# Two cross-attention layers on eight cores: main attention by head pair and query half, context keys folded into the query weights

## The chip, the cores and the metric

One Trainium2 chip; the kernel runs on 8 of its cores. Each core works on one of eight independent batch elements and exchanges nothing with the others. The metric is the device time in microseconds (us) of the slowest core.

## The reference, cut to what matters

Inputs of one batch element: x (256 queries x 160) and ctx (1601 rows x 96). The first layer is a gated attention over the first 32 rows of ctx (two sets of 16 tokens, 20 heads of 8), followed by an output projection and a residual. The second layer has 8 heads of 20 and an attention of its own for the last 4 rows of ctx, `ca`:

```python
query = h @ Wq                       # h: 256 x 160, output of layer 0
hs = mha(query, enc @ Wk, enc @ Wv)  # enc: the first 1597 rows of ctx, 8 heads
ca_q1 = einsum('btc,th->bch', ca, Wq_ca)[:, indices, :]   # 96 rows, repeated to 256
ca_q2 = mha(ca_q1, h, h) @ Wq
ca_hs2 = mha(ca_q2, ca @ Wk_ca, ca @ Wv_ca)
out = (hs + ca_hs2) @ Wout + b_out + h
```

`mha` scales the scores by 1/sqrt(20) and takes a softmax over the keys.

## The kernel before, in words

Every engine has its own program, and all go through one list of steps, the string `ORDER`; each engine picks the steps in which it has a part (its dictionary `do`). Nothing reorders them afterwards. Engines wait for one another by semaphores. SP issues most DMAs from one queue, in the order in which they are written.

Layer 0 runs first, interleaved with the projection of the keys (`ring:k`, L427) and values of the main attention. Keys and queries are kept as three bf16 parts, and six products of parts are stacked in the partitions of `ka` and `qa` (122 rows: two of row maxima, six times 20). The parts are computed in `kp` and `qp` with another layout. SP moves them: 18 DMAs `ka<-kp` (`move`, L354) for head pairs 0 and 1, then `qscr<-qp`, `qa<-qscr`, and later, through memory, six `ka<-kscr` (`load3`, L362) for pairs 2 and 3.

The main attention has four head pairs (`PAIRS`). The row maximum of each head and query comes first, from an own computation of the scores with the queries in the partitions: 32 steps `max:n`, eight for a pair (`SLOTS`). A step is two times four bf16 matmuls (`mm4`: four groups of 32 columns of the array) into the bank pair `sx`, and one VectorE reduction (L1017). `max:8` is the first of pair 1 and waits for `ka_loaded[1]`. After the eighth step of a pair VectorE makes the negated maximum in two bf16 parts (`pair_max`), TensorE turns it (`max_rows`), and ScalarE copies it to the first rows of `qa`, so that the scores come out with it subtracted.

Then, for head pair p and key tile t (13 tiles of 128 keys, the last of 61), `scores(p, t)` makes 128 keys x (2 heads x 256 queries) in one PSUM bank: eight bf16 matmuls with 32 weight columns and 256 streamed columns. ScalarE takes the exponential of the 128 x 512 tile into `pr` (a ring of 12). `values(p, i)` multiplies two key tiles with the values: four fp32 matmuls of 256 streamed columns into four column groups of `U`; the trace records each fp32 matmul twice, in two passes. The last pair is in two query halves of 128 columns, `U` and a part of `sx`, so that its projection can start by halves (`last`, `project`).

The `ca` chain is spread between these steps: `ca_scores`, `ca_turn` (transposes into `U`), `ca_first`, `ca_second` (its product with Wq), `ca_scores2` (full-array matmuls with the block-diagonal keys `k2b`), `ca_repeat`, `join`. The keys and values of the four rows (`ring:cak`) and the product of their values with the output weights (`ring:vw`) use the two `ring` banks in which the key projection and, later, the scores are made (`USES`). `M` is one bank for small products, handed on from step to step (`m_free`). `collect`, `turn_z` and `join` normalise the finished pairs and project them.

## Time and profile before

| what | value |
|---|---|
| three timed runs | 83.42, 84.23, 84.34 us (median 84.23) |
| the profiled execution | 83.54 us |
| its spans, first to last instruction | 80.7 to 81.8 us, slowest core 5 |
| TensorE busy (core 5) | 76.1 us, 93% of the span, 1445 matmuls |
| VectorE, ScalarE, GpSimd busy | 54.1, 54.4, 19.1 us |
| moved by DMA | 7.17 MB |

The times are those of whole executions; the profile's times count from the first instruction of a core, and 83.54 - 81.8 = 1.74 us lie around the span. In the profile PE is a matmul, PEld a weight load of TensorE; every matmul has one.
### The profile page before, as it was taken

What the parts mean: (1) busy time and instruction counts of PE and PEld (TensorE: products, weight loads), DVE (VectorE), ACT (ScalarE), POOL (GpSimd) and SP (SyncE); (2) the same over time, 40 slices, a digit from 0 to 9 for tenths busy, and PEclk for the clock granted to TensorE, in tenths of its full rate; (3) what the DMA queues carried; (4) which work ended last, traced back from release to release, by engine and by line L of the source; (5) the groups of instructions that cost most, each with busy time, mean ns of one, the idle gap of its engine ahead of it and who ended that gap; (6) DMA issues with size and microseconds to landing.
All of it is one profiled execution on the core that took longest, in us unless ns stands there. A gap on an engine that the chain in (4) does not pass through costs nothing.

```text
span 81.8 us, 3388 instructions; the slowest of 8 cores (80.7 to 81.8 us)
## 1 busy us (share of the span) xinstructions
PE 76.1 (93%) x1445; PEld 54.9 (67%) x1445; DVE 54.1 (66%) x111; ACT 54.4 (67%) x118; POOL 19.1 (23%) x36
## 2 busy tenths in 40 slices
PE   6989997999999899999999998999999999999930
PEld 2359674699766565756686775877667776879810
DVE  0015899997539999979786778489998950102080
ACT  0701297696822447539998797499999989999400
POOL 7244899309350001273800000000000000000000
PEclk9999999999999999999999999999999999999999
DMA  0799985953236668602453640000000000000002
GB/s 6 99 216 210 181 292 74 330 159 99 64 94 175 152 157 187 151 26 79 93 144 91 172 115 6 8 0 8 0 0 8 0 8 0 8 0 8 0 16 68
DMA packets 5556, 7.17 MB, mean 88 GB/s; under 512 B 978, under 2 KB 4422, under 8 KB 5542
## 3 DMA queue, kind: packets, MB, share of 16 engines
q1 hardware_dynamic: 5062, 6.68, 32.1%
q10 hardware_dynamic: 480, 0.28, 2.0%
q8 instruction: 11, 0.18, 0.9%
q14 instruction: 3, 0.02, 0.1%
HBM read 3.86 MB, written 0.74 MB: 56 GB/s over the span
## 4 chain that ended last, share of the span: by engine, by line
PE 76%; DVE 13%; DMA 5%; issue 2%; ACTq 0%; DVEq 0%
PE sx L400 21%; PE U L400 18%; PE ring L400 18%; PE M L400 14%; DMA wk<-w 5%; DVE e L932 3%; PE U L410 3%; DVE mx L1017 2%; DVE o L1084 2%; PE sx L410 1%; DVE kr L932 1%; DVE m0x L952 1%; DVE d L962 1%; DVE hT L986 1%; DVE qp L932 1%
## 5 line engine op out<-in xcount | busy, mean ns | idle before, releaser
L1017 DVE TENSOR_REDUCE mx<-sx 128x1 f32<-128x800 f32 (+1 forms) x32 | 30.3, 982 | 4.1 <-PE sx L400 4.0
L782 ACT ACTIVATE pr<-ring 128x512 f32<-128x512 f32 (+1 forms) x46 | 26.2, 598 | 3.5 <-PE ring L400 2.5
L400 PE MATMUL ring<-qa,ka 122*32 122x256 bf16 (+1 forms) x352 | 19.6, 273 | 0.2
L400 PE MATMUL sx<-ka,qa 122*32 122x400 bf16 (+1 forms) x256 | 17.1, 334 | 0.0
L400 PE MATMUL U<-pr,v 128*32 128x256 f32 (+1 forms) x208 | 16.7, 355 | 0.4 <-issue 0.4
L400 PEld LDWEIGHTS ring<-qa,ka 122*32 122x32 bf16 (+1 forms) x352 | 10.7, 95 | 5.2 <-ACT pr L782 1.6
L400 PEld LDWEIGHTS sx<-ka,qa 122*32 122x32 bf16 x256 | 7.3, 96 | 2.6 <-issue 0.8
L400 PEld LDWEIGHTS U<-pr,v 128*32 128x32 f32 x208 | 7.7, 110 | 1.4 <-issue 0.8
L1127 POOL TENSOR_TENSOR kp<-kr,kp 128x400 bf16<-128x400 f32 x4 | 4.5, 1152 | 3.3 <-ACT kp L782 3.3
L782 ACT ACTIVATE pc<-M,cm 128x256 f32<-128x256 f32 x6 | 2.8, 470 | 3.6 <-DVE cm L1035 3.6
L400 PE MATMUL M<-const-bfloat16-1.0 128*128 128x512 bf16 (+1 forms) x11 | 4.1, 420 | 0.0
L400 PE MATMUL ring<-cT,wk 96*128 96x400 f32 (+1 forms) x16 | 4.1, 505 | 0.0
L400 PE MATMUL U<-const-bfloat16-1.0 128*128 128x512 bf16 x6 | 3.2, 538 | 0.8 <-PEq L1255 0.8
L1127 POOL TENSOR_TENSOR pc<-pc,crec 128x512 f32<-128x512 f32 x3 | 3.1, 1040 | 3.2 <-DVE crec L1040 3.2
L1089 DVE TENSOR_REDUCE sev<-cT 96x1 f32<-96x16 f32 x1 | 0.2, 166 | 5.2 <-DMA wk<-w 5.2
L782 ACT ACTIVATE pr<-sx 128x512 f32<-128x512 f32 x6 | 3.5, 608 | 0.0
L1062 DVE RECIPROCAL rec<-M 128x4 f32<-128x4 f32 x3 | 0.5, 177 | 4.5 <-PE M L400 4.5
L782 ACT ACTIVATE qa<-M 2x512 bf16<-2x512 f32 (+1 forms) x5 | 2.7, 543 | 1.0 <-PE M L400 0.9
L400 PE MATMUL M<-hT,caqb 128*32 128x256 f32 x48 | 3.2, 382 | 0.0
L782 ACT ACTIVATE e<-e 128x320 f32<-128x320 f32 (+1 forms) x3 | 1.7, 557 | 2.2 <-DVE e L932 2.1
L400 PE MATMUL sx<-pr,v 128*32 128x128 f32 x52 | 3.1, 274 | 0.0
L782 ACT ACT_TABLE_LOAD x1 | 1.3, 1283 | 2.6 <-issue 2.6
(156 smaller groups left out, 130.6 us busy)
## 6 DMA issues: line engine op xcount, KB each, us to landing
ka<-kp SPq DMA_DIRECT2D x6, 250.0 KB
ka<-kp SPq DMA_DIRECT2D x12, 62.5 KB
ka<-kscr SPq DMA_DIRECT2D x6, 125.0 KB
lt<-late SPq DMA_DIRECT2D x1, 502.0 KB, 6.4
...
```

The lines of the kernel that those rows point to most:

```text
L400: return nc.tensor.matmul(o, lhs, rhs, start=start, stop=stop)
L410: return nc.tensor.transpose(o, i, ident)
L782: return nc.scalar.activation(o, i, func, **kw)
L932: return nc.vector.tensor_tensor(o, a, b, op)
L952: nc.vector.reduce_max(m0x[:, t, g], groups(bank), AX.X).then_inc(m0_ready, 1)
L962: nc.vector.reduce_sum(d0[:, t, g], groups(e0[:, t, w]), AX.X).then_inc(d0_summed, 1)
L986: last = nc.vector.scalar_tensor_tensor(out=hT[:, g, qt[t]], in0=h_bank[t][:, g * P:(g + 1) * P], scalar=E("b0p")[:, g:g + 1], in1=hT[:, g ...
L1017: nc.vector.tensor_reduce(mx[:, p, half, 2 * t + h % 2:2 * t + h % 2 + 1], both, AX.XY, ALU.max)\
L1062: nc.vector.reciprocal(rec[:, p], o[:, :, :, D1]).then_inc(rec_ready, 1)
L1084: nc.vector.scalar_tensor_tensor(out=o1[:, t, :], in0=project_bank(t, j)[:, HP * (1 - j):HP * (1 - j) + D], scalar=rec[:, FIRST, t, j:j + ...
L1089: nc.vector.reduce_sum(sev[:, :], cT[:, 0:T0], AX.X).then_inc(sev_ready, 1)
L1127: return nc.gpsimd.tensor_tensor(o, a, b, op)
```

## The change

The unit of the main phase is a block b: head pair b // 2, query half b % 2 (eight blocks). `scores(b, i)` makes two key tiles x two heads x 128 queries, again 128 x 512 in a bank, now with 16 matmuls of 128 streamed columns. In the seventh unit of a block the 61 keys of the last tile, padded to 64 (the ones row of `ka` is zero for the pads), stand for one head in partitions 0 to 63 and for the other in 64 to 127, so that this unit is four matmuls and an exponential of 128 x 128. `values(b, i)` follows with four fp32 matmuls of 128 streamed columns, 64 in the last unit. Each block has four steps of maxima and a `max_rows` of its own; from the third block on the two bf16 parts of the maximum are made on GpSimd (`top`).

In the `ca` chain `ca_second` goes. `ca_weights` multiplies the keys of the four rows with a second, transposed copy of Wq (`wqt`, 256 KB, one more DMA of the SP queue) beforehand, and `ca_scores2` takes the result. `ca_keys` and `ca_weights` use `M` in place of the ring; `ca_turn` uses `M` in place of `U`. The small full-array products are in column groups (`mm4`). The list of steps is new: `ca_weights` and `ca_first` stand later, three score units stand ahead of `max:8`, and the last block's halves are finished one after the other, with `project:0` and `project:1` at the end.

```diff
@@ -41,9 +42,11 @@
 SLOTS = 8
 HALF = ((0, 400, 400), (799, 1198, 399))
 NP = 12
-QUADS = (KT + 1) // 2
-WHOLE = 5
-WARM = 12
+UNITS = (KT + 1) // 2
+BLOCKS = QT * PAIRS
+BSLOTS = SLOTS // QT
+EARLY_TOPS = 2
+WARM = 11
 
 EARLY = dict(mask_q=HGR, mask_h=HG, mask_v=PAD, b0p=G, logits=3, ident=P)
 MASKS = sum(n for name, n in EARLY.items() if name != "ident")
...
             sp.dma_start(wqca[:, :], wqcaw).then_inc(caq_loaded, 16)
             sp.dma_start(can[:, :], ca_n).then_inc(caq_loaded, 16)
             sp.dma_start(wca[:, :], wcaw).then_inc(ca_loaded, 16)
             sp.dma_start(lt[:, :], late).then_inc(late_loaded, 16)
+            sp.dma_start(wqt[:, :, :, :], wqtw).then_inc(wqt_loaded, 16)
 
             def move(a, ready, done, heads, w):
 
...
+            def ca_weights():
+
+                pe.wait_ge(kv2_ready, 1)
+                pe.wait_ge(late_loaded, 16)
+                pe.wait_ge(wqt_loaded, 16)
+                pe.wait_ge(*m_free("ca_weights"))
+                for g in range(G):
+                    mm4(M[:, 0:D], v2b[:, g, :], lt[:, OL["wo1"]][:, g * D:(g + 1) * D], g == 0, g == G - 1)
+                for a in range(G):
+                    for g in range(G):
+                        at = D + (a * G + g) * HG * NCA
+                        last = mm4(M[:, at:at + HG * NCA], wqt[:, g, a, :], k2b[:, g].rearrange("p h t -> p (h t)"))
+                last.then_inc(vw_full, 1)
...
-            def max_rows(p):
-
-                pe.wait_ge(mp_ready, p + 1)
-                pe.wait_ge(*m_free("max_rows", p))
-                for h in range(HP):
-                    for t in range(QT):
-                        last = mm(M[0:MR, (QT * h + t) * P:(QT * h + t + 1) * P], mp[:, p, 2 * t + h, :], identb[:, :])
+            def max_rows(b):
+
+                p, t = divmod(b, QT)
+                pe.wait_ge(mp_ready, b + 1)
+                pe.wait_ge(*m_free("max_rows", b))
+                for j in range(HP):
+                    last = mm(M[0:MR, j * P:(j + 1) * P], mp[:, b, j, :], identb[:, :])
                 last.then_inc(mt_full, 1)
 
-            def scores(p, t):
-
-                n = p * KT + t
-                if t == 0:
-                    pe.wait_ge(mrow_ready, p + 1)
+            def scores(b, i):
+
+                p, t = divmod(b, QT)
+                n, k = b * UNITS + i, (b - BLOCKS + 1) * UNITS + i
+                if i == 0:
+                    pe.wait_ge(mrow_ready, b + 1)
                 if n < 2:
 
                     before, j = USES[n - 2]
                     pe.wait_ge(use_read[before], j + 1)
-                elif n < (PAIRS - 1) * KT + 2:
+                elif k < 2:
                     pe.wait_ge(exp_done, n - 1)
-                elif n < (PAIRS - 1) * KT + 4:
+                elif k == 2:
                     pe.wait_ge(sx_read, PAIRS * SLOTS)
                 else:
-                    pe.wait_ge(exp_done, n - 3)
-                rows = P if t < KT - 1 else LAST
-                for i in range(HP):
-                    last = mm4(score_bank(n)[0:rows, i * S:(i + 1) * S], ka[:, HP * p + i, t * P:t * P + rows],
-                              qa[:, HP * p + i, :])
+                    pe.wait_ge(exp_done, n - 2)
+                for c in range(2 if i < UNITS - 1 else 1):
+                    for j in range(HP):
+                        h, key = HP * p + j, (2 * i + c) * P
+                        if i < UNITS - 1:
+                            at = (HP * c + j) * P
+                            last = mm4(score_bank(n)[:, at:at + P], ka[:, h, key:key + P], qa[:, h, qt[t]])
+                        else:
+
+                            last = mm4(score_bank(n)[j * HK:(j + 1) * HK, 0:P], ka[:, h, key:KW], qa[:, h, qt[t]])
                 last.then_inc(st_full, 1)
 
-            def values(p, i):
-
-                tiles = range(2 * i, min(2 * i + 2, KT))
...
+            def values(b, i):
+
+                p, t = divmod(b, QT)
+                n, bank = b * UNITS + i, value_bank(b)
                 if i == 0:
-                    if p == 0:
+                    if b == 0:
                         pe.wait_ge(v_read, 5)
-                        pe.wait_ge(ct_read, 3)
-                    else:
+                        pe.wait_ge(hn_ready, 1)
+                    elif t == 0:
                         pe.wait_ge(u_read, p)
-                    if p == FIRST:
+                    elif b == BLOCKS - 1:
                         pe.wait_ge(sx_read, PAIRS * SLOTS)
-                pe.wait_ge(exp_done, p * KT + tiles[-1] + 1)
-                for q in range(QT if p == FIRST else 1):
-                    bank, cols = (last_bank(q), qt[q]) if p == FIRST else (U[:, 0:S], slice(0, S))
-                    for t in tiles:
-                        for j in range(HP):
-                            at = (HP * j + t % 2) * PAD
-                            last = mm(bank[at:at + PAD, :], v[:, t, HP * p + j, :],
-                                      pr[:, (p * KT + t) % NP, j * S + cols.start:j * S + cols.stop], t < 2, t >= KT - 2)
+                pe.wait_ge(exp_done, n + 1)
+                for c in range(2):
+                    for j in range(HP):
+                        group, weights = bank[(HP * j + c) * PAD:(HP * j + c + 1) * PAD], v[:, min(2 * i + c, KT - 1), HP * p + j, :]
+                        if i < UNITS - 1:
+                            at = (HP * c + j) * P
+                            last = mm(group, weights, pr[:, n % NP, at:at + P], i == 0, False)
+                        else:
+
+                            part = slice(c * HK, (c + 1) * HK)
+                            last = mm(group[:, part], weights, pr[:, n % NP, part], False, True)
                 last.then_inc(pv_done, 1)
-
...
-            def ca_second():
-
+            def ca_scores2():
                 pe.wait_ge(c1_read, 1)
-                pe.wait_ge(*m_free("ca_second"))
-                for g in range(G):
-                    for a in range(G):
-                        last = mm4(M[:, g * NC2:(g + 1) * NC2], wq[:, a, g, :], c1T[:, a, :], a == 0, a == G - 1)
-                last.then_inc(c2_full, 1)
-
-            def ca_scores2():
-                pe.wait_ge(c2_read, 1)
+                pe.wait_ge(vw_read, 1)
                 pe.wait_ge(*m_free("ca_scores2"))
-                for g in range(G):
-                    last = mm(M[0:NC2, g * HG * NCA:(g + 1) * HG * NCA], c2T[:, g, :],
-                              k2b[:, g, :, :].rearrange("p h t -> p (h t)"))
+                for a in range(G):
+                    last = mm4(M[0:NC2, 0:H1 * NCA], c1T[:, a, :], kw[:, a, :], a == 0, a == G - 1)
                 last.then_inc(sc_full, 1)
 
             def ca_repeat():
@@ -730,7 +745,7 @@
                 pe.wait_ge(zt_read, 1)
                 pe.wait_ge(*m_free("join"))
                 for t in range(QT):
-                    mm4(M[:, t * D:(t + 1) * D], p2e[:, qt[t]], vw[:, :], True, False)
+                    mm4(M[:, t * D:(t + 1) * D], p2e[:, qt[t]], vw, True, False)
...
-
-                dve.wait_ge(sx_read, SLOTS * (p + 1))
-                nc.vector.tensor_reduce(nm[:, :], mx[:, p, :, :].rearrange("p a b -> p b a"), AX.X, ALU.max, negate=True)\
-                    .then_inc(max_chain, 1)
-                dve.wait_ge(max_chain, 2 * p + 1)
-                nc.vector.tensor_copy(mp[:, p, :, 0], nm[:, :]).then_inc(max_chain, 1)
-                dve.wait_ge(max_chain, 2 * p + 2)
-                tt(mp[:, p, :, 1], nm[:, :], mp[:, p, :, 0], sub).then_inc(mp_ready, 1)
+            def top(b):
+
+                dve.wait_ge(sx_read, BSLOTS * (b + 1))
+                nc.vector.tensor_reduce(nm[:, b], mx[:, b].rearrange("p a b -> p b a"), AX.X, ALU.max, negate=True)\
+                    .then_inc(nm_ready, 1)
+                if b < EARLY_TOPS:
+                    dve.wait_ge(nm_ready, b + 1)
+                    nc.vector.tensor_copy(mp[:, b, :, 0], nm[:, b]).then_inc(max_chain, 1)
+                    dve.wait_ge(max_chain, b + 1)
+                    tt(mp[:, b, :, 1], nm[:, b], mp[:, b, :, 0], sub).then_inc(mp_ready, 1)
 
             def max_step(n):
...
+            def top(b):
+
+                pool.wait_ge(nm_ready, b + 1)
+                nc.gpsimd.tensor_copy(mp[:, b, :, 0], nm[:, b]).then_inc(max_chain, 1)
+                pool.wait_ge(max_chain, b + 1)
+                tt(mp[:, b, :, 1], nm[:, b], mp[:, b, :, 0], sub).then_inc(mp_ready, 1)
 
...
                           hn[:, t, :].rearrange("p (h d) -> p h d", d=PAD)[:, :, 0:D1],
                           lt[:, OL["b1n"]].rearrange("p (h d) -> p h d", d=D1), add)
             last.then_inc(res_ready, 1)
+            for b in range(EARLY_TOPS, BLOCKS):
+                top(b)
 
```

Three places show how the instructions stand. First TensorE in the middle of the main phase (before: pairs 0 and 1, the maxima of pair 2). `ring` is a bank of scores, `U` collects values, `sx` has the maxima, `M<-wca,p2w` is `ca_repeat`, `M<-identb,mp` is `max_rows`, `M<-cT,wca` is `ca_keys`; 32x256 are weight columns and streamed columns of one matmul, "x8" their number. Before:

```order
L400 MATMUL ring1<-qa,ka 32x256 x8
L400 MATMUL ring0<-qa,ka 32x256 x8
L400 MATMUL sx0<-ka,qa 32x399 x8
L400 MATMUL U<-pr,v 32x256 x4
L400 MATMUL ring1<-qa,ka 32x256 x8
L400 MATMUL U<-pr,v 32x256 x4
L400 MATMUL ring0<-qa,ka 32x256 x8
L400 MATMUL sx1<-ka,qa 32x400 x8
L400 MATMUL ring1<-qa,ka 32x256 x8
L400 MATMUL M<-wca,p2w 32x256 x4
```

After, at the same maxima:

```order
L413 MATMUL M<-identb,mp 2x128 x2
L413 MATMUL ring0<-qa,ka 32x128 x16
L413 MATMUL U<-pr,v 32x128 x8
L413 MATMUL ring1<-qa,ka 32x128 x16
L413 MATMUL sx1<-ka,qa 32x399 x8
L413 MATMUL ring0<-qa,ka 32x128 x16
L413 MATMUL U<-pr,v 32x64 x4
L413 MATMUL sx0<-ka,qa 32x399 x8
L413 MATMUL ring1<-qa,ka 32x128 x16
L413 MATMUL M<-cT,wca 32x4 x16
L413 MATMUL ring0<-qa,ka 32x128 x16
```

A score group before is eight matmuls of 256 columns, after it is 16 of 128; a value group is four of 256 before and four of 128 after, with twice as many groups.

Second, TensorE around `max:8`. Before, it is the first row `sx1<-ka,qa 32x400` here (`M<-hT,caqb` is `ca_scores`, `U<-em,hT` is `turn_h`, `U<-em,pc` is `ca_turn`):

```order
L400 MATMUL ring1<-wk1,cT 61x160
L400 MATMUL ring0<-cT,wca 128x4 x4
L410 MATMUL U<-em,hT 128x128 x4
L400 MATMUL M<-hT,caqb 32x256 x8
L400 MATMUL sx1<-ka,qa 32x400 x8
L400 MATMUL sx0<-ka,qa 32x400 x8
L410 MATMUL U<-em,pc 128x128 x4
L400 MATMUL ring1<-lt,v2b 32x160 x8
L400 MATMUL sx1<-ka,qa 32x399 x8
L400 MATMUL M<-identb,mp 2x128 x4
```

After, it is the row `sx1<-ka,qa 32x400` behind `U<-em,hT`:

```order
L413 MATMUL ring0<-qa,ka 32x128 x16
L413 MATMUL M<-hT,caqb 32x256 x8
L413 MATMUL sx0<-ka,qa 32x399 x8
L413 MATMUL ring1<-qa,ka 32x128 x16
L413 MATMUL ring0<-qa,ka 32x128 x16
L423 MATMUL U<-em,hT 128x128 x4
L413 MATMUL sx1<-ka,qa 32x400 x8
L413 MATMUL M<-hT,caqb 32x256 x8
L413 MATMUL sx0<-ka,qa 32x400 x8
L413 MATMUL sx1<-ka,qa 32x399 x8
L413 MATMUL ring1<-qa,ka 32x128 x16
```

Three score groups of block 0 stand ahead of `max:8` where there was none, and the last `ca_scores` has moved behind it.

Third, SP's queue around the key moves (`ka<-kp`). Before:

```order
L344 DMA wca<-wcaw 96x768
L345 DMA lt<-late 128x1004
L354 DMA ka<-kp 20x2x800 x12
L354 DMA ka<-kp 20x4x1600 x6
L375 DMA qscr<-qp 128x3x256
```

After:

```order
L356 DMA wca<-wcaw 96x768
L357 DMA lt<-late 128x1004
L358 DMA wqt<-wqtw 128x512
L367 DMA ka<-kp 20x2x800 x12
L367 DMA ka<-kp 20x4x1600 x6
L388 DMA qscr<-qp 128x3x256
```

The load of `wqt` stands ahead of the 18 moves; nothing else of this queue changes its place.

## Rows read from the trace of the kernel before

**Rows 1.** Spans and mean granted clock of the cores.

```profile
core 0: 80.9 us, clock 0.999
...
core 4: 80.7 us, clock 0.990
core 5: 81.8 us, clock 1.000
```

**Rows 2.** The page of core 5: the span, TensorE's share, the code queue (packets, MB, share).

```profile
span 81.8 us, 3388 instructions; the slowest of 8 cores (80.7 to 81.8 us)
...
PE 76.1 (93%) x1445; PEld 54.9 (67%) x1445; DVE 54.1 (66%) x111; ACT 54.4 (67%) x118; POOL 19.1 (23%) x36
...
q8 instruction: 11, 0.18, 0.9%
```

**Rows 3.** Busy us and instructions from max:8 to the last matmul.

```profile
35.62:77.97 42.35, 41.84 (x1090) 31.73 (x1086) 27.50 (x49) 36.11 (x74) 3.64 (x5) 1.00 0.14 36
```

**Rows 4.** SP's timeline: start, us, DMAs issued.

```profile
12.12 0.42 SPq L345 DMA_DIRECT2D lt<-late  x1
12.66 16.35 SPq L354 DMA_DIRECT2D ka<-kp  x18
29.13 0.97 SPq L375 DMA_DIRECT2D qscr<-qp  x1
```

**Rows 5.** DMA busy tenths, 40 slices of 33.0 to 36.2 us.

```profile
DMA  4666978657754753654654437110000000000000
```

**Rows 6.** Timeline around max:8.

```profile
34.79 1.07 PE L400 MATMUL M<-hT,caqb 128*32 128x256 f32 x16
...
35.62 0.52 PEld L400 LDWEIGHTS sx<-ka,qa 122*32 122x32 bf16 x16 [0.24 <-issue]
...
36.47 0.66 PE L410 MATMUL U<-em,pc 128*128 128x128 f32 x4
```

**Rows 7.** TensorE's timeline in the last pair's values.

```profile
71.12 0.42 PE L400 MATMUL sx<-pr,v 128*32 128x128 f32 x8
71.33 0.42 PE L400 MATMUL U<-pr,v 128*32 128x128 f32 x8
71.55 0.42 PE L400 MATMUL sx<-pr,v 128*32 128x128 f32 x8
```

**Rows 8.** TensorE's timeline in the query projection of the second half.

```profile
27.36 0.52 PE L400 MATMUL M<-qp,sel 128*32 128x128 bf16 x24 [0.24 <-DVE qp L932]
27.70 0.50 PE L400 MATMUL U<-qp,sel 128*32 128x256 bf16 x12
```

**Rows 9.** Timeline at two stalls, core 5.

```profile
44.93 0.34 PEld L400 LDWEIGHTS ring<-qa,ka 122*32 122x32 bf16 x15 [0.43 <-issue]
...
51.19 0.12 PEld L400 LDWEIGHTS U<-pr,v 128*32 128x32 f32 x3 [0.84 <-issue]
```

**Rows 10.** Instructions (x) up to, between and behind the stalls.

```profile
0.00:44.93 44.93, 43.13 (x584) 29.71 (x584) 32.65 (x68) 26.07 (x62) 19.12 (x36) 1.00 0.57 140
44.93:51.19 6.26, 5.87 (x126) 4.14 (x126) 5.15 (x10) 5.08 (x10) 0.00 (x0) 1.00 0.35 97
51.19:55.71 4.52, 4.51 (x125) 3.78 (x128) 3.14 (x7) 3.56 (x8) 0.00 (x0) 1.00 0.02 4
```

**Rows 11.** DMA views of 42.4 to 43.5, 48.6 to 49.8, 52.2 to 53.6 us.

```profile
GB/s 58 0 596 0 0 0 0 0 0 0 0 0 0 0 0 0 0 0 0 0 0 0 0 0 0 0 0 0 0 0 0 0 0 0 0 0 0 0 0 0
...
q8 instruction: 1, 0.02, 5.4%
...
GB/s 0 546 0 0 0 0 0 0 0 0 0 0 0 0 0 0 0 0 0 0 0 0 0 0 0 0 0 0 0 0 0 0 0 0 0 0 213 0 0 0
...
q8 instruction: 1, 0.02, 5.6%
...
GB/s 0 0 468 0 0 0 0 0 0 0 0 0 0 0 0 0 0 0 0 0 0 0 0 0 0 0 0 0 0 0 0 0 0 0 0 0 0 0 0 0
...
q8 instruction: 1, 0.02, 5.0%
```

**Rows 12.** Timeline of core 4 at its stall.

```profile
50.12 0.12 PEld L400 LDWEIGHTS U<-pr,v 128*32 128x32 f32 x3 [0.54 <-issue]
```

**Rows 13.** TensorE's groups by form, 35.6 to 78.1 us: the second ca products.

```profile
L400 PE MATMUL M<-c1T,wq 128*32 128x96 f32 x32 | 0.8, 246 | 0.0
...
L400 PE MATMUL M<-k2b,c2T 128*96 128x16 f32 x4 | 0.5, 241 | 0.0
```

**Rows 14.** ScalarE's exponentials, 35.6 to 78.1 us.

```profile
L782 ACT ACTIVATE pr<-ring 128x512 f32<-128x512 f32 x42 | 23.8, 598 | 3.4 <-PE ring L400 2.5
```

**Rows 15.** Timeline of the end.

```profile
76.66 0.28 ACT L782 ACTIVATE us<-U 128x128 f32<-128x128 f32 x1 [0.73 <-PE U L400]
...
76.99 1.30 PE L400 MATMUL sx<-lt,us 128*32 128x162 f32 x32
```

More of the change, by code:

```diff
@@ L86 @@
-max:0 max:1 queries:1 split:1 ring:k:4 max:2 max:3 place:1 place:2 rest:4 ca_scores:0 max:4 max:5 ring:v:3
-second_part:4 max:6 ca_scores:1 max:7 ca_weigh:0 ring:v:4 ring:cak:0 turn_h ca_weigh:1 ca_scores:2 max:8 max:9
-ca_weigh:2 ca_turn:0 ring:vw:0 max:10 max_rows:0 ca_turn:1 max:11 scores:0:0 scores:0:1 ca_turn:2 scores:0:2
-max:12 max:13 scores:0:3 values:0:0 scores:0:4 ca_first scores:0:5 max:14 scores:0:6 ca_second max:15 scores:0:7
-scores:0:8 ca_scores2 scores:0:9 values:0:1 scores:0:10 max:16 max_rows:1 max:17 scores:0:11 ca_exp2 scores:0:12
@@ L96 @@
-values:2:1 collect:1 scores:2:10 scores:2:11 values:2:2 max_rows:3 values:2:3 scores:2:12 values:2:4 scores:3:0
-scores:3:1 scores:3:2 values:2:5 values:2:6 scores:3:3 scores:3:4 scores:3:5 scores:3:6 collect:2 values:3:0
-values:3:1 turn_z scores:3:7 scores:3:8 scores:3:9 scores:3:10 join scores:3:11 values:3:2 scores:3:12
-values:3:3 values:3:4 last:0 last:1 project:0 project:1
+tokens kb gz rest:0 max0:0 max0:1 busy:2 queries0:0 busy:3 ring:k:0 gl sub0:0 exp0:0 sub0:1 sum0:0 exp0:1 sum0:1
+invert0:0 gate_exp invert0:1 weigh0:0 weigh0:1 rest:1 scores0:0 gate vb queries0:1 token_values ring:k:1 max0:2
@@ new lines @@
+sub0:2 rest:2 rest:3 ring:k:2 second_part:0 scores0:1 turn0:0:0 sum0:2 turn0:0:1 second_part:1 residual0:0
+ring:k:3 values0:0 exp0:2 invert0:2 early_v:0 second_part:2 second_part:3 project0:0 early_v:1 early_v:2
+queries:0 turn0:1:0 weigh0:2 turn0:1:1 values0:1 split:0 place:0 project0:1 residual0:1 max:0 max:1 queries:1
+ring:caq:0 split:1 max:2 max:3 ring:k:4 place:1 place:2 ca_scores:0 max:4 ring:v:3 rest:4 max:5 max:6 ca_weigh:0
+max_rows:0 ring:v:4 scores:0:0 ca_scores:1 max:7 second_part:4 scores:0:1 scores:0:2 turn_h max:8 ca_scores:2
@@ L283, in score_bank @@
         def score_bank(n):
-            k = n - (PAIRS - 1) * KT
-            if k >= 0 and k % 4 >= 2:
-                return sx[k % 2][:, 512:1024]
-            return ring[(len(USES) + (n if k < 0 else n - k + k % 2)) % 2]
+            k = n - (BLOCKS - 1) * UNITS
+            if k >= 0:
+                k %= 3
+                if k == 2:
+                    return sx[1][:, 512:1024]
+                n = (BLOCKS - 1) * UNITS + k
+            return ring[(len(USES) + n) % 2]
         def part0(n):
@@ L301, in m_free @@
         def m_free(name, *args):
[L303 to L304 removed]
+            told = dict(place=lambda i: (qa_ready, 2), ca_scores=lambda n: (cs_exp, n + 1), max_rows=lambda b: (mrow_ready, b + 1), ca_turn=lambda n: (ct_read, n + 1), ca_keys=lambda: (kv2_ready, 1), ca_weights=lambda: (vw_read, 1),
+                        ca_first=lambda: (c1_read, 1), ca_scores2=lambda: (sc_read, 1),
                         ca_repeat=lambda: (pe_read, 1), turn_z=lambda: (zt_read, 1), join=lambda: (zp_added, 1),
@@ L785, in value_tiles @@
                 if i == 0:
-                    act.wait_ge(v_padded, 4)
-                t0, t1 = 3 * i, min(3 * i + 3, KT)
-                rows = P if t1 < KT else LAST
-                f(v[0:rows, t0:t1, :, 0:D1],
-                  bank[0:rows, 0:(t1 - t0) * D].rearrange("p (t h d) -> p t h d", h=H1, d=D1)).then_inc(v_read, 1)
+                    act.wait_ge(v_padded, 5)
+                if i < KT // 3:
+                    last = f(v[:, 3 * i:3 * i + 3, :, 0:D1], bank[:, 0:3 * D].rearrange("p (t h d) -> p t h d", h=H1, d=D1))
+                else:
+                    for q in range(QT):
+                        half = slice(q * HK, (q + 1) * HK)
+                        last = f(v[half, KT - 1, q::HP, 0:D1], bank[half, 0:D].rearrange("p (h d) -> p h d", d=D1)[:, q::HP, :])
+                last.then_inc(v_read, 1)
             def early_v(i):
@@ L925, in _ @@
                     do[name](*args)
-                elif name == "ring" and args[0] != "cak":
+                elif name == "ring":
                     ring_read(*args)
```

206 lines of the change are left out of this document (100 added, 106 removed).

## The prediction

> **What bounds the kernel now.** I read the table of cores first: core 5 is the slowest at 81.8 us, its clock is full, and the other cores are within a microsecond [rows 1]. The profiled execution took 83.54 us, so 1.74 us lie around the span; the median of the three timed runs is 84.23, 0.69 above it. I make the sum against 83.54 and say at its end what it is against the median.
>
> The page has TensorE busy for 93% of the span [rows 2], and the table of stretches has it busy for 41.84 of the 42.35 us from the eighth step of the key maxima (max:8) to the last matmul [rows 3]. So behind max:8 TensorE sets the end. Ahead of max:8 it doesn't. The key maxima of pair 1 need keys that 18 DMAs of the SP queue bring; SP issues these without a wait between 12.66 and 29.0 us [rows 4]; the transfers of the stretch ahead of max:8 run dry in the 32nd of the 40 slices, at about 33 + 32 x 0.08 = 35.56 us [rows 5], and the weight load of max:8 starts at 35.62 [rows 6]. So max:8 is released by the queue.
>
> A busy TensorE is of two kinds, though: limited by the columns that stream through it, or by how fast it is given instructions. This matters, because the main phase keeps its columns and doubles its instructions. Streaming first: eight value matmuls of 128 columns start every 0.215 us (71.12, 71.33, 71.55) [rows 7]. 24 selector matmuls of 128 columns in bf16 take 0.52 us with the latency of the last one in it, where the next group starts 0.34 us after them [rows 8]: 14 ns each. So a smaller matmul costs TensorE no more per column in these rows.
>
> Then the instructions. The page's table of queues has "q8 instruction: 11, 0.18 MB" [rows 2], 16 KB a packet; 1445 matmuls and 1445 weight loads over 11 packets are 263 each. The timeline of core 5 has TensorE's weight loads stand still twice with "issue" as the releaser, nothing that the profile shows: until 44.93 us and until 51.19 us [rows 9]. Between these two points it runs 126 matmuls and 126 loads [rows 10]. So a packet holds 252 of them here. The DMA view shows when packets came: one starts at about 42.47 (third slice) and takes 5.4% x 16 x 1.1 = 0.95 us; the next starts at 48.64 and takes 1.08; the next at 52.31, taking 1.12 [rows 11]. Put together: 42.47 + 0.95 = 43.42, the stall ends 1.51 us later; 48.64 + 1.08 = 49.72, the stall ends 1.47 us later; and the packet behind the second stall starts 1.12 us after it has ended. Each packet is asked for only when TensorE enters the one before. So a packet's cycle is 1.1 (to the start of its transfer) + 1.0 (transfer) + 1.5 (until it runs) = 3.6 us. Before, TensorE takes 4.5 us for the packet after 51.19 [rows 10], slower than this cycle, which is why the waits are rare: core 4 shows the 51.19 one too, 0.54 us long [rows 12].
>
> **The change, part by part.**
>
> *Front.* One more DMA (wqt, 256 KB) stands in the SP queue right ahead of the 18 key DMAs. A neighbour's issue (lt) took 0.42 us with 12.66 - 12.12 = 0.54 to the next [rows 4], so the keys land 0.45 us later. TensorE reaches max:8 sooner by its own work, but waits there: nothing gained, +0.45, max:8 at 36.1. Bounds: 0, if the transfers and not the issues limit, to +0.9 if the 256 KB also take the keys' bandwidth.
>
> *Streaming work behind max:8.* Scores: 48 full units of 16 matmuls x 14 ns = 0.224 us and 8 of four, 11.2 us, against 52 tiles x 8 matmuls of twice the columns, 28 ns each, 11.6. Values: 48 units of 0.215 and 8 of half the columns, 0.11, 11.2 us, against 28 units of twice 0.215, 12.0. ca_second's 32 recorded matmuls go with some 0.7 of their 0.8 us, and 0.4 of the 0.5 us of the four full-array ones [rows 13]. In come kw and the keys of the four tokens, 32 recorded matmuls of 16 and of 4 columns each; before has none so small, so between nothing and ca_second's 0.7 each, and I take 0.25, near the 14 ns x 32 that half its columns would need. ca_scores:2 moves behind max:8 (+0.9), three score units move ahead of it (-0.7). Sum -0.4 - 0.8 - 0.7 - 0.4 + 0.5 + 0.9 - 0.7 = -1.6; the many small steps with a drain of their own stay, and I take -1.4 (bounds -2.4 and 0). ScalarE's exponentials keep their size, 0.6 us each [rows 14], and lose half the work of the last tiles; VectorE's maxima are the same 32. Both lie beside TensorE.
>
> *Instructions.* The order of instructions has 48 x 16 + 8 x 4 = 800 score matmuls in place of 416, and 224 value matmuls, recorded twice since they are fp32, 448 in place of 260. With the small edits I count 2078 matmuls against 1445, each with its load: 4156 instructions against 2890. From max:8 on they are 3360, against 2176 [rows 3]. At 252 to 3.6 us TensorE is given 70 a microsecond. Before it used 2176 / 42.35 = 51. After, a score unit and a value unit together are 24 matmuls, 48 instructions, in 0.44 us: 109 a microsecond. With the maxima among them, 8 matmuls of 400 columns at 400/128 x 14 = 44 ns, 0.35 us a step, the packets have 2.3 to 3.0 us of work each. So every packet waits for the next one, and the end is set by the count of packets.
>
> The first packet border behind which this counts: instruction 584 + 584 = 1168 is the one at 44.93 [rows 10], with packets of about 252. In the new order this count falls between max:13 and max:14. From max:8 there are six maxima (2.1), seven score units (1.6), four value units (0.9), one ca_scores (1.07 us with its latency) and two ca_turn (0.66) [rows 6], together some 2.0 when the latencies overlap, and max_rows: 6.7 us of work, at 36.1 + 6.7 = 42.8 us. Behind it stand 4156 - 1168 = 2988 instructions: 11 full packets (2772) and 216 more. 11 x 3.6 = 39.6 us. While the last keys are moved, 42.97 to 46 us and beyond, a packet is held up: the one that ended the stall at 51.19 left at 48.64, though the border had been passed at 44.93, 2.6 us later than 1.1 [rows 9, 11]; I take 1.5 of it (0 to 3). The last 216 are 2.8 us by their streaming.
>
> Last matmul: 42.8 + 39.6 + 1.5 + 2.8 = 86.7 us, against 77.97. From there to the end 81.8 - 77.97 = 3.8, less 0.1 as project:0 need not wait for a copy [rows 15]: span 90.4, time 92.1 against 83.54. Against the median, +0.69: **92.8 us**. The other reading of the step, a free flow of instructions, makes it 83.54 + 0.45 - 1.4 - 0.1 = 82.5, or 83.2 against the median.
>
> The Trainium skill, "Runtime: NRT & Kernel Launch", section "Instruction fetch mechanics", says that code comes in 16 KiB blocks of 256 instructions, that the next is fetched while the current one runs, and that crossing a border is "mostly hidden". The block size agrees with my rows; "mostly hidden" held in before only as its packets last over 3.6 us. If it held here, the time would be the 83.2 of the other reading, my first rival.
>
> **The rivals.**
>
> *Code stays hidden (faster or no change).* Should a packet's cycle shrink when TensorE asks sooner, for instance if 0.5 of the 1.1 us and most of the 1.5 us were slack, the price of the doubling is nothing. The point from which it decides: a cycle under about 2.5 us, the work of a packet. For it: in most of before there are no waits; the sequencer may ask earlier in a program that runs short. Against: both stalls show the same 1.5 us behind a transfer, at a moment when TensorE had nothing else to do. It gives 82.2 to 84.6, by what wqt costs and the -1.4 brings: 0.09 within 1%, 0.08 faster.
>
> *A shorter cycle.* If the 1.1 us ahead of the transfer were 0.5, a cycle is 3.0 and TensorE stalls only in the richer packets: 33 us for 39.6, 86.2 at 3.0 us and 89.5 at 3.3. Chance 0.13.
>
> *A floor per matmul (slower, another way).* If each score matmul cost the 0.215 / 8 = 27 ns of a value matmul of as many columns [rows 7], a unit would take 0.43 us, 0.21 more: 50 x 0.21 = 10 us, 92 to 94, with the score units grown and no gaps between packets. Against it, the 24 matmuls with 0.34 us to the next group [rows 8] are at 14 ns. Chance 0.02. In the Trainium skill, "TensorE: Matmul & The Clock Gate", section "Wait — 56ns, not 53.3ns?", start-to-start never falls under about 25 ns, which by an estimate from it would be 0.40 us a unit; the 14 ns disagree.
>
> *Waits elsewhere (slower).* If TensorE isn't short of instructions, but the front is later by 0.9 us, a ring bank waits for ScalarE at each new block, or GpSimd is late with a block's maxima, the end comes at 85 to 87. Chance 0.03.
>
> **How the numbers follow.** The forecast, every packet waiting, has 0.65 and reaches from 90 to 96 by its own bounds (a cycle of 3.5 or 3.8, hold-up 0 to 3, wqt 0 to 0.9). About 1% (0.84 us) is what a measurement of this kernel tells from no change. Faster by more 0.08, within it 0.09, slower 0.83. For 8 in 10 I go from 85.5, through the shorter cycle, to 95.5.
>
> **What would show it.** The page would have 16 instruction packets of q8 in place of 11, and TensorE's share of the span well under 93%. From 43 us on the list of waits would have "issue" ahead of TensorE's loads 11 times for 0.6 to 1.3 us, about 3.6 us apart, 252 instructions apart, and ScalarE and VectorE idle with it. Score groups of 128 columns would still take 0.22 us a unit, and max:8 would start at about 36.1. I am wrong if TensorE runs 252 instructions in 2.5 us one time after the other, or if 16 matmuls take 0.4 us.

## The result, and the profile after

The changed kernel takes 95.27 us (median of 4 runs, 95.0 to 95.37) where the kernel before took 83.97 (83.42 to 84.34): 1.136 times as long, 95% interval [1.130, 1.141]. The profiled execution took 95.37 us. The forecast was 92.8, with 85.5 to 95.5 as its range. Some executions of the kernels below had a core or a die at a lower clock and are left out of the comparisons, which leaves a single time for two of them.

The page of the slowest core, number 4, against [rows 2]:

```profile
span 93.1 us, 4690 instructions; the slowest of 8 cores (91.4 to 93.1 us)
...
PE 77.2 (83%) x2078; PEld 59.1 (64%) x2078; DVE 54.2 (58%) x111; ACT 53.8 (58%) x126; POOL 21.7 (23%) x50
...
q8 instruction: 16, 0.26, 1.3%
```

TensorE is busy for 1.1 us more than before, but in a span that is 11.3 us longer: 83% for 93%. It has 2078 matmuls for 1445, and its code comes in 16 packets for 11. The chain that ended last now has a share of "issue" that was 2% of it before:

```profile
PE 70%; issue 11%; DVE 7%; DMA 6%; SPq 2%; ACT 0%; DVEq 0%
```

The list of waits says who waits for whom (engine, line, releaser: us in total, times, longest):

```profile
DVE mx L1032 <- PE sx L413: 11.0, 10, 2.2
ACT pr L796 <- PE ring L413: 10.1, 15, 2.6
...
PEld ring L413 <- issue: 7.1, 8, 2.7
...
PE ring L413 <- issue: 5.4, 5, 2.4
```

VectorE and ScalarE wait for TensorE, up to 2.2 and 2.6 us at a time, and TensorE waits for nothing that the profile shows. Two of these stops in the timeline:

```profile
51.96 0.58 PE L413 MATMUL ring<-qa,ka 122*32 122x128 bf16 x13 [2.40 <-issue]
51.96 0.31 PEld L413 LDWEIGHTS ring<-qa,ka 122*32 122x32 bf16 x12 [2.68 <-issue]
...
64.05 0.23 PEld L413 LDWEIGHTS ring<-qa,ka 122*32 122x32 bf16 x15 [1.42 <-issue]
64.05 0.40 PE L413 MATMUL ring<-qa,ka 122*32 122x128 bf16 x15 [1.18 <-issue]
```

The table of stretches answers to [rows 10]. It is cut where these stops end, and at 43.12 and 55.84 by the count of instructions, as TensorE does not stop there. Its columns are the stretch, its length, then busy us and instructions (x) of PE, PEld, DVE, ACT, POOL, the granted clock, the DMA share and GB/s:

```profile
36.31:43.12 6.81, 6.65 (x185) 4.46 (x189) 6.38 (x12) 5.66 (x16) 3.54 (x4) 1.00 0.40 95
43.12:46.38 3.26, 3.24 (x141) 2.59 (x133) 2.64 (x5) 2.96 (x7) 1.98 (x6) 1.00 0.40 100
46.38:51.96 5.58, 3.18 (x127) 2.61 (x127) 3.58 (x5) 3.07 (x8) 0.59 (x3) 1.00 0.30 87
51.96:55.84 3.88, 3.88 (x127) 3.67 (x127) 0.90 (x5) 2.07 (x4) 0.00 (x0) 0.56 0.02 4
55.84:60.18 4.34, 3.31 (x136) 2.56 (x127) 2.49 (x3) 2.91 (x6) 0.00 (x0) 1.00 0.02 4
60.18:64.05 3.87, 2.69 (x128) 2.44 (x129) 1.48 (x4) 2.21 (x5) 0.39 (x2) 1.00 0.02 4
64.05:67.73 3.68, 3.03 (x127) 2.77 (x127) 2.81 (x3) 2.79 (x6) 0.00 (x0) 1.00 0.02 4
67.73:71.54 3.81, 2.82 (x126) 2.64 (x126) 1.22 (x3) 2.40 (x5) 0.39 (x2) 1.00 0.02 4
71.54:75.29 3.75, 3.12 (x127) 2.71 (x128) 3.26 (x5) 2.50 (x5) 0.00 (x0) 1.00 0.02 4
75.29:79.02 3.73, 2.96 (x127) 2.78 (x126) 1.42 (x4) 2.58 (x6) 0.39 (x2) 1.00 0.02 4
79.02:82.71 3.69, 3.19 (x126) 2.48 (x126) 0.92 (x5) 2.98 (x7) 0.00 (x0) 1.00 0.02 4
82.71:86.16 3.45, 3.07 (x127) 2.72 (x127) 0.49 (x1) 2.41 (x6) 0.00 (x0) 1.00 0.02 5
86.16:89.30 3.14, 2.94 (x100) 2.44 (x99) 0.86 (x4) 1.14 (x5) 0.00 (x0) 1.00 0.02 5
```

Each stretch from 46.38 to 86.16 has 252 to 263 matmuls and loads, one packet. But for the first they last 3.45 to 4.34 us, whatever TensorE's own work in them is (2.69 to 3.31 us in most); the one from 46.38 lasts 5.58. The DMA views answer to [rows 11]: the packet asked for after 46.38 starts at about 49.35 and the one after 60.18 at 61.30 + 3.5 x 0.035 = 61.42 us:

```profile
GB/s 0 197 504 0 0 0 0 197 0 0 0 0 0 0 0 0 0 0 0 0 0 0 0 0 0 0 0 0 0 0 0 0 0 0 0 0 0 0 0 0
...
q8 instruction: 1, 0.02, 5.6%
...
GB/s 0 0 0 468 0 0 0 0 0 0 0 0 0 0 0 0 0 0 0 0 0 0 0 0 0 0 0 0 0 0 0 0 0 0 0 0 0 0 0 0
...
q8 instruction: 1, 0.02, 5.2%
```

The second one takes 5.2% x 16 x 1.4 = 1.16 us, until 62.58, and its code runs at 64.05, 1.47 us later: the cycle is 1.24 + 1.16 + 1.47 = 3.87 us. The pieces of work themselves cost what [rows 7] and [rows 8] say. In the timeline a unit's 16 score matmuls are followed by the next group 0.22 us later, and eight value matmuls by the next 0.23 us later:

```profile
64.91 0.44 PE L413 MATMUL ring<-qa,ka 122*32 122x128 bf16 x16
65.13 0.44 PE L413 MATMUL U<-pr,v 128*32 128x128 f32 x8
65.36 0.22 PE L413 MATMUL ring<-qa,ka 122*32 122x128 bf16 x1
```

### The profile page after: what moved, and what is told of

Read it like the earlier page. It is cut to its first block, busy times and chain, and to the rows that moved or that the text cites. A ratio compares the mean times of both kernels' runs of the same rounds, so it can differ in the third digit from the quotient of the medians.

```text
span 93.1 us, 4690 instructions; the slowest of 8 cores (91.4 to 93.1 us)
## 1 busy us (share of the span) xinstructions
PE 77.2 (83%) x2078; PEld 59.1 (64%) x2078; DVE 54.2 (58%) x111; ACT 53.8 (58%) x126; POOL 21.7 (23%) x50
## 4 chain that ended last, share of the span: by engine, by line
PE 70%; issue 11%; DVE 7%; DMA 6%; SPq 2%; ACT 0%; DVEq 0%
PE sx L413 19%; PE ring L413 19%; PE U L413 16%; PE M L413 12%; DMA cT<-ctx_t 6%; PE M L423 2%; DVE mx L1032 2%; DVE qp L946 1%; DVE o L1098 1%; DVE qr L1008 1%; SPq L335 1%; DVE qp L1012 1%; DVE hT L1000 1%; PE U L423 1%; SPq L336 1%
## 5 line engine op out<-in xcount | busy, mean ns | idle before, releaser
L796 ACT ACTIVATE pr<-ring 128x512 f32<-128x512 f32 (+1 forms) x54 | 28.2, 548 | 11.0 <-PE ring L413 10.1
L413 PE MATMUL ring<-qa,ka 122*32 122x128 bf16 x768 | 22.7, 225 | 5.4 <-issue 5.4
L413 PEld LDWEIGHTS ring<-qa,ka 122*32 122x32 bf16 x768 | 17.3, 99 | 8.5 <-issue 6.8
L413 PE MATMUL U<-pr,v 128*32 128x128 f32 (+1 forms) x392 | 16.9, 273 | 0.6 <-issue 0.6
L413 PEld LDWEIGHTS U<-pr,v 128*32 128x32 f32 x392 | 11.3, 114 | 1.4 <-issue 1.1
L413 PEld LDWEIGHTS sx<-ka,qa 122*32 122x32 bf16 x256 | 6.6, 98 | 3.2 <-issue 1.4
L1200 POOL CAST mp<-nm 128x2 bf16<-128x2 f32 x6 | 1.1, 188 | 30.5 <-DVE nm L1019 30.5
L796 ACT ACTIVATE qa<-M 2x256 bf16<-2x256 f32 (+1 forms) x9 | 3.3, 365 | 1.1 <-PE M L413 1.0
L1139 POOL TENSOR_TENSOR caqb<-caq,em 128x384 f32<-128x384 f32 x2 | 1.9, 989 | 5.6 <-ACT caq L796 5.6
L796 ACT ACTIVATE kp<-ring 128x400 bf16<-128x400 f32 x4 | 2.0, 498 | 1.6 <-PE ring L413 1.4
```

What stands on the lines that cost most here:

```text
L413: return nc.tensor.matmul(o, lhs, rhs, start=start, stop=stop)
L796: return nc.scalar.activation(o, i, func, **kw)
L1139: return nc.gpsimd.tensor_tensor(o, a, b, op)
L1200: nc.gpsimd.tensor_copy(mp[:, b, :, 0], nm[:, b]).then_inc(max_chain, 1)
```

## The experiments

The question was whether the packets of code are the cause, or something else of the new form: small matmuls, order, ca chain, load. The first three kernels add instructions to the kernel before and nothing else.

### Instructions added to the kernel before

Value units in 128 columns, four of seven in pairs 0 to 2:

```diff
-                for q in range(QT if p == FIRST else 1):
-                    bank, cols = (last_bank(q), qt[q]) if p == FIRST else (U[:, 0:S], slice(0, S))
+                for q in range(1 if p < FIRST and i in (0, QUADS - 2, QUADS - 1) else QT):
...
+                        bank, cols = U[:, qt[q]], qt[q]
```

> The kernel before with four of the seven value units of pairs 0 to 2 in 128 columns: 2368 instructions from max:8 on in place of 2176, 56 a microsecond, 4.4 to 4.5 us a packet and above the cycle of 3.6 to 3.8 us nearly everywhere. Code theory: within 0.5 us of before, 83.7 to 84.2 us. If every small matmul has a price of its own, 96 more recorded ones cost in proportion to the 1.27 times of the split scores: 5.5 x 192 / 800 = 1.3 us, 85.0 us.

Measured: 84.13 us (83.77 to 84.21), ratio 1.012 [1.006, 1.017] to the kernel before of the same chip (83.42). That is 0.7 us above it by the medians and 1.0 by the ratio, for at most 0.5 expected and 1.3 by a price per matmul, and so doesn't tell. The trace does: with 92 recorded matmuls more, the stretch from max:8 to the last matmul is as long as before (core 0 of both, first the kernel before; the medians of the eight cores are 41.42 and 41.44):

```profile
36.07:77.47 41.40, 41.32 (x1090) 31.44 (x1082) 27.84 (x50) 36.16 (x74) 3.59 (x5) 1.00 0.14 37
```

```profile
35.71:77.14 41.43, 41.36 (x1182) 33.45 (x1182) 27.45 (x50) 36.38 (x74) 2.79 (x4) 1.00 0.15 37
```

Where the 0.7 us lie stays open: in the profiled executions the median spans are 81.0 and 80.9 us.

Score matmuls in 128 columns:

```diff
-                    last = mm4(score_bank(n)[0:rows, i * S:(i + 1) * S], ka[:, HP * p + i, t * P:t * P + rows],
-                              qa[:, HP * p + i, :])
+                    for q in range(QT):
+                        last = mm4(score_bank(n)[0:rows, i * S + q * P:i * S + (q + 1) * P], ka[:, HP * p + i, t * P:t * P + rows],
+                                  qa[:, HP * p + i, qt[q]])
```

> The kernel before with one edit: each score matmul of 256 streamed columns is issued as two of 128. Work, order, DMAs and waits stay. From max:8 on TensorE gets 2976 instructions in place of 2176. Code theory (a packet of 252 instructions cannot follow the one before sooner than 3.6 to 3.8 us): 11.8 packets want 44 us where 42.3 were needed, and the stretch that is rich in scores more: 87 to 89 us, with issue waits at packet borders. Rival, a fixed price per small score matmul: 50 units x 0.2 us, 93 to 94 us, without waits. Rival, only the new order or the ca chain cost time: 84 us.

Measured: 89.09 us (88.4 to 89.18), ratio 1.072 [1.062, 1.081]. In the profile of its slowest core nine packets, from the end of one stop at 44.73 to that of another at 79.26, last 34.53 us, 3.84 each, with 1147 + 1142 = 2289 instructions, 254 each:

```profile
44.73:79.26 34.53, 31.53 (x1147) 24.64 (x1142) 21.20 (x39) 28.49 (x55) 0.00 (x0) 1.00 0.10 27
```

This is the code theory's case; the price per matmul would have made it 93 to 94 without such waits.

Scores, values and the maxima (400 columns as 2 x 200), as many instructions as the changed kernel:

```diff
+                for at, k0 in ((0, a), (512, b)):
+                    for c0, c1 in ((0, 200), (200, w)):
+                        last = mm4(sx[1 - n % 2][:, at + c0:at + c1], qa[:, h, qt[t]], ka[:, h, k0 + c0:k0 + c1])
```

> The kernel before with the scores in 128 columns, four of the seven value units of pairs 0 to 2 in 128 columns and each matmul of the maxima as two of 200 columns. Work, order, DMAs and waits stay; some 3550 instructions from max:8 on, a little more than the changed kernel's 3360. Code theory: 14.1 packets x 3.75 us + 1.5 us held up while keys are loaded = 54 us against 42.3: 95 to 97 us, as slow as the changed kernel with none of its order, ca chain or wqt. Rival, order and ca chain: 84 us.

Measured: 95.74 us, a single time and so without an interval; 83.6 for the kernel before. On its core 4, at full clock, eight packets, from the end of one stop to that of another, last 3.87 us each, with 254 instructions:

```profile
46.39:77.33 30.94, 23.76 (x1018) 20.90 (x1017) 19.58 (x36) 20.15 (x38) 0.00 (x0) 1.00 0.09 21
```

So the kernel before, in its own order, with its own ca chain and without wqt, is made as slow as the changed one by instructions alone.

### Fewer instructions in the changed kernel

The edit with 64 columns; the other kernel has 128 in its place.

```diff
-                            last = mm4(score_bank(n)[:, at:at + P], ka[:, h, key:key + P], qa[:, h, qt[t]])
+                            for c0 in range(0, P, 64):
+                                last = mm(score_bank(n)[c0:c0 + 64, at:at + P], ka[:, h, key + c0:key + c0 + 64], qa[:, h, qt[t]])
```

> The changed kernel with its score matmuls on 64 weight columns in place of 32: 8 matmuls a unit for 16, so some 2560 instructions from max:8 on for 3360. Everything else as in the changed kernel. Code theory: 10.2 packets x 3.75 us = 38 us, less than the streaming needs, so nearly all issue waits go and the time falls to 83 to 86 us, unless groups of 64 stream worse. Rival, blocks of half the queries are slow for another reason (banks, exponentials, maxima on GpSimd): stays at 92 to 95 us.

> The changed kernel with its score matmuls on all 128 weight columns: 4 matmuls a unit for 16, about 2180 instructions from max:8 on, as many as in the kernel before. Code theory: no issue waits from packets at all; what is left is how well full-array matmuls with their weight loads stream: at 55 ns each 82 to 84 us, at 110 ns (load not hidden) 4 x 0.055 x 50 = 11 us more, 93 to 95 us, without gaps at packet borders.

Measured: 92.34 us (91.42 to 92.56) with 64 columns, ratio 1.105 [1.096, 1.114]; with 128 columns 91.27, a single time. The stops at the borders are gone: the longest wait of the score loads is 0.3 us (64 columns, core 6) and 0.4 us (128 columns, core 4) in place of 2.7. The stretch from max:8 to the last matmul, 52.0 to 52.9 us in the changed kernel, is 49.23 us on all eight cores with 64 columns, to 0.01 us, and 48.85 on seven of them with 128 (50.35 on core 7, with a granted clock of 0.97). But that is far above the 41.4 us of the kernel before. The waits of the 128-column kernel on core 4 are many and short:

```profile
PEld ring L413 <- issue: 7.1, 28, 0.4
```

and its timeline shows the price of a unit:

```profile
61.02 0.40 PE L413 MATMUL ring<-qa,ka 122*128 122x128 bf16 x4
61.34 0.43 PE L413 MATMUL U<-pr,v 128*32 128x128 f32 x8
61.70 0.23 PE L413 MATMUL ring<-qa,ka 122*128 122x128 bf16 x1
```

Four wide score matmuls take 0.32 us to the next group and the eight value matmuls behind them 0.36, together 0.68 us where the narrow ones take 0.45. The value matmuls are the same as before, so the change of width costs, and not only the wide matmul. Where two score units follow one another, the second costs no more than a narrow one (0.55 us for both, 0.55 - 0.32 = 0.23):

```profile
70.77 0.62 PE L413 MATMUL ring<-qa,ka 122*128 122x128 bf16 x8
71.32 0.52 PE L413 MATMUL sx<-ka,qa 122*32 122x399 bf16 x8
```

With 64 columns a pair of groups takes 0.34 + 0.36 = 0.70 us on core 4. Were the 0.23 us paid in each of the 48 units, it would be 11 us; as units also stand side by side, it is less, and what the stretch shows is 7.4 us above the kernel before. With the 64-column case my forecast failed (83 to 86): I had left out that TensorE pays each time it goes from groups of one width to another. The Trainium skill, "TensorEngine Tiling (Array Packing)", section "Key Properties", says that a change of tiling mode drains TensorE; these rows agree, with 0.23 us for the way there and back. So these two kernels show that the stops go with the instructions, and do not show what the block form would cost without them.

### The held-up packet

```diff
+                    sp.wait_ge(sx_full, 12 + 2 * t)
                     sp.dma_start(ka[rows, DH:H1, :], kscr3[PARTS_K[t]].rearrange("(d h) n -> d h n", h=HP)).then_inc(ka_loaded[2], 16)
```

> The changed kernel with SP waiting for the steps of the maxima 12, 14, 16, 18, 20, 22 ahead of one each of the six loads of the keys of pairs 2 and 3, which are issued back to back otherwise. Same bytes. In the changed kernel the packet that follows the border at 46.4 us starts 3.0 us after it in place of 1.2, and TensorE stands still for 2.6 us. If the key loads in the queues hold it up, that wait falls to 1 us and the time by 1.5 to 2 us, to 93.3 to 93.8 us. If the packet is late for another reason, the time stays at 95.3.

Measured: 92.9 us (92.63 to 93.61), ratio to the kernel before 1.115 [1.106, 1.123] for 1.136 of the changed kernel: 1.8 us are gone. The stretch that lasted 5.58 us lasts 3.84, the next one 4.25 (core 2):

```profile
45.26:49.10 3.84, 3.18 (x127) 2.62 (x127) 2.85 (x4) 2.98 (x7) 0.15 (x1) 1.00 0.27 76
49.10:53.35 4.25, 2.55 (x126) 2.21 (x126) 2.09 (x7) 2.22 (x5) 0.39 (x2) 1.00 0.11 34
```

So the key loads, when they are issued together, hold up the packet of code.

### The load of wqt and the folded keys

Behind the moves, in the changed kernel:

```diff
-            sp.dma_start(wqt[:, :, :, :], wqtw).then_inc(wqt_loaded, 16)
...
             for a in range(3):
                 move(a, 4, ka_loaded[1], slice(HP, DH), slice(0, KW))
+            sp.dma_start(wqt[:, :, :, :], wqtw).then_inc(wqt_loaded, 16)
```

> The changed kernel with the load of wqt issued behind the 18 key moves in place of ahead of them. The keys of pair 1 land some 0.5 us sooner, so max:8 starts sooner by that, and as the packets follow one another at a fixed pace from 43 us on the whole chain moves with it: 94.5 to 95.0 us for 95.3. If it stays at 95.3, the keys were limited by their transfers and wqt costs nothing. Rival that wqt holds up much more (its bytes too): 94.3 or less.

Measured: 94.03 and 94.78 us, ratio 1.130 [1.119, 1.141]: not told apart from the changed kernel. The time is near the forecast, but the reason that I gave for it is wrong: max:8 starts later and not sooner, at 36.3 to 37.0 us on the eight cores (median 36.7) where the changed kernel has 35.1 to 36.3 (35.7). What makes up for it lies at the held-up packet. The six key loads are issued 3.2 to 4.0 us later, and the stop that was 2.3 to 3.4 us is 1.2 to 1.8 (waits of the loads on the eight cores). On core 1:

```profile
36.88 0.52 PE L413 MATMUL sx<-ka,qa 122*32 122x400 bf16 x8 [1.74 <-issue]
47.34 2.61 SPq L374 DMA_DIRECT2D ka<-kscr  x6
51.44 0.38 PE L413 MATMUL ring<-qa,ka 122*32 122x128 bf16 x13 [1.24 <-issue]
```

In the changed kernel these loads come at 43.53 (core 4):

```profile
43.53 2.84 SPq L375 DMA_DIRECT2D ka<-kscr  x6
```

The next two load the table into the kernel before, unused, at either place.

> The kernel before with the load of wqt where the change puts it, ahead of the 18 key moves, and never used. Everything else as before. The step of the prediction says +0.45 us (0 to 0.9): 84.0 to 84.4 us with before at 83.7.

> The kernel before with the same load behind the 18 key moves, and never used. If its 256 KB compete with the keys of pair 1 on their way, max:8 starts 1.5 to 2 us later than before and the time is 85.3 to 85.9 us; if the queues work strictly in order, it costs nothing.

Measured: ahead 83.98 us, ratio 1.008 [1.004, 1.012], 0.7 us; behind 85.42 us, ratio 1.028 [1.022, 1.034], 2.3 us by the ratio. With the load behind, TensorE stands ready and waits for the keys ahead of max:8 (core 3):

```profile
34.18 0.61 PE L403 MATMUL M<-hT,caqb 128*32 128x256 f32 x8
36.89 0.86 PE L403 MATMUL sx<-ka,qa 122*32 122x400 bf16 x16 [2.10 <-issue]
```

On this core it starts at 36.89 for 35.82 before; over the eight cores the median is 36.8 for 36.0, and every core waits, 0.4 to 2.1 us. The queue does not keep a later load away from the keys on their way. With the load ahead the median is 35.7: no later start is seen there. A part of both costs lies elsewhere, behind the last matmul. From its end to the end of the span the kernel before has 3.5 us, these two have 4.1 (medians). SP takes longer to issue the output, here before and after the change:

```profile
78.73 1.34 SPq L394 DMA_DIRECT2D out<-o  x2
```

```profile
89.49 1.73 SPq L407 DMA_DIRECT2D out<-o  x2
```

It is 1.34 us on every core of the four kernels without the table wqt and 1.70 to 1.74 on every core of the nine with it, whether it is used or not and wherever it is loaded; why, no run shows. On core 3, the slowest with the load behind, the granted clock was also 0.51 from 38 to 41 us, after the wait, and its stretch from max:8 to the last matmul is 42.95 us for 41.4.

The folded keys alone, in the kernel before, with wqt behind the moves and kw made in the ring bank:

```diff
-max:12 max:13 scores:0:3 values:0:0 scores:0:4 ca_first scores:0:5 max:14 scores:0:6 ca_second max:15 scores:0:7
+max:12 max:13 scores:0:3 values:0:0 scores:0:4 ca_first scores:0:5 max:14 scores:0:6 max:15 scores:0:7
...
+                    for a in range(G):
+                        for g in range(G):
+                            at = D + (a * G + g) * HG * NCA
+                            last = mm4(bank[:, at:at + HG * NCA], wqt[:, g, a, :], k2b[:, g].rearrange("p h t -> p (h t)"))
```

> The kernel before with only the folded keys of the change: ca_second goes, kw is made beside vw in the ring bank, ca_scores2 is in column groups, wqt is loaded behind the key moves. The main phase keeps its units; about as many instructions as before (2906 for 2890). TensorE saves 0.7 + 0.4 and pays 0.25 us: 0.8 us faster than the kernel before, 83.0 for 83.8, as TensorE is busy without a gap there; if the chain c1T to scores had been hidden behind something else, nothing.

Measured: 84.56 and 85.11 us, ratio 1.015 [1.006, 1.025]. Slower, as the load at this place is. From max:8 to the last matmul it needs 41.27 us for 41.42 (medians of the cores), so folding gives some 0.15 of the 0.8 us expected. So once more with wqt last in the queue and the chain later:

```diff
-scores:1:12 max:26 scores:2:0 values:1:3 scores:2:1 max:27 scores:2:2 values:1:4 scores:2:3 max:28 scores:2:4
+scores:1:12 max:26 scores:2:0 values:1:3 scores:2:1 max:27 ca_weights scores:2:2 values:1:4 scores:2:3 max:28 scores:2:4
...
             load3()
+            sp.dma_start(wqt[:, :, :, :], wqtw).then_inc(wqt_loaded, 16)
```

> As the kernel with only the folded keys, but wqt is loaded last in SP's queue, behind the keys of pairs 2 and 3, and kw, ca_scores2, ca_exp2, ca_weigh2 and ca_repeat stand later in the order (behind max:27 to block values:2:4). If the slowdown of the earlier version came from the load of wqt among the key moves (max:8 started at 37.2 us for 35.3 to 36.0), it is gone, and the 0.8 us that TensorE saves shows: 82.6 to 83.2 us against 83.4 to 84.0. If folding itself costs, it stays above the kernel before.

Measured: 84.43 us (83.94 to 85.17), ratio 1.016 [1.007, 1.026]: no gain either. From max:8 to the last matmul it needs as long as before, though TensorE has less to do (core 0, against the row of the kernel before shown with the first experiment):

```profile
36.45:77.96 41.51, 41.05 (x1094) 31.41 (x1094) 27.69 (x50) 36.16 (x74) 3.20 (x5) 1.00 0.19 43
```

and the waits of the score loads for ScalarE's exponentials grow (core 0, first the kernel before):

```profile
PEld ring L400 <- ACT pr L782: 1.7, 8, 0.3
```

```profile
PEld ring L403 <- ACT pr L787: 2.6, 10, 0.5
```

0.9 us more wait is about what TensorE should have saved. The kernel's whole time is 1.0 us or more above before, though its main stretch is as long. The record places that: the part behind the last matmul is 4.2 us for 3.5 (medians of the cores), with the longer issue of the output, and max:8 starts at 36.2 for 36.0. No kernel of this study beats the one before.

## Why the prediction was right, and where it missed

**What bounds the kernel.** The front is set by the key transfers, as I had it: with an unused load behind the moves TensorE waits for max:8 on every core. "Behind max:8 TensorE sets the end" was too simple: with less work for TensorE the waits for ScalarE's exponentials grow by 0.9 us, and the stretch keeps its length. This step stood under the -1.4 us of the other reading, which would have been worth less.

**Front.** Forecast max:8 at 36.1 us; it starts at 36.31 on core 4, and the load ahead costs 0.7 us by itself, for 0.45 forecast, inside the bounds of 0 to 0.9. Both agreements are luck. Core 4 is the latest of the eight: the median is 35.7 us, for 36.0 before. And what the load ahead costs is seen behind the last matmul (4.1 for 3.5 us), not at max:8. That a load ahead of the moves makes the keys later, no run shows.

**Instructions.** Right: 2078 matmuls, 16 packets, and TensorE's waits for ScalarE, VectorE and GpSimd stay small. The stops are somewhat fewer and more uneven than forecast: nine waits of the matmuls, of 0.4 to 2.4 us, for eleven of 0.6 to 1.3. I counted the score matmuls before as 416; the order has 400, since the last tile needs half of them, and the -0.4 us of the scores in the streaming sum goes with that.

**The sum.** The border that I put at 42.8 us is, by the count of instructions, at 43.12. From there 11 packets end at 86.16: 43.0 us, where I had 39.6 + 1.5 = 41.1. The first lasted 3.26 us, shorter than a cycle, as nothing had been held up yet; the second 5.58; the other nine 34.20, 3.80 each. **The step that was mis-sized is the cycle**: I took 3.6 us from two stops of one core, with 1.1 to the start of a transfer; here that part is 1.24 and the transfer 1.16 at the stop of 64.05, and over eleven packets the 0.2 us make 2.2, less 0.5 for the short first one. The held-up packet cost 5.58 - 3.80 = 1.8 us for 1.5, and the experiment with the loads spread gives 1.8 back. The last part is 89.1 - 86.16 = 2.9 for 2.8, where 89.1 is the end of the last matmul:

```profile
87.75 1.35 PE L413 MATMUL sx<-lt,us 128*32 128x162 f32 x32
```

From there to the end of the span 4.0 us for 3.7. The 3.7 came from 77.97 as the end of the last matmul before, but [rows 15] have it at 76.99 + 1.30 = 78.29, so that 3.5 us lay behind it. Altogether 93.1 us of span for 90.4. That the time misses by only 2.5 us has some luck in it: the span is 2.7 us longer than forecast and 2.3 us lie around it for 1.74, but the median is 0.1 below the profiled execution, where I had put it 0.69 above.

**Code that stays hidden.** Refuted, by the borders and by the two kernels with split matmuls. The Trainium skill, "Runtime: NRT & Kernel Launch", section "Instruction fetch mechanics", has the crossing of a border "mostly hidden". The trace shows blocks of its size and disagrees on the cost: nine stops of 0.4 to 2.4 us. Its picture of the next block being fetched while the current one runs is what the rows show; that fetch took 3.8 us from border to border here, and hides only behind a block with more work than that.

**The other rivals.** A shorter cycle: refuted, it is longer. A floor per matmul: refuted, 16 in 0.22 us; its 92 to 94 us held my forecast too, so the time alone could not have told the two apart. By the Trainium skill, "TensorE: Matmul & The Clock Gate", section "Wait — 56ns, not 53.3ns?", with its 25 ns start to start, the 16 would have been 0.40 us, an estimate from it. Waits elsewhere: of those that I named, the banks, ScalarE and GpSimd hardly show in the waits of TensorE (its score loads wait 0.5 us in all for the exponentials).
